# One program block for all four stages of an attention and experts layer, and another order of work at the beginning of stage one

**Profiler page.** One profiled execution on the slowest core, in us unless ns is written; L12 is line 12 of the kernel. 1 busy time (PEld: TensorE's weight loads), 2 busy tenths in 40 slices (PEclk: granted clock), 3 DMA queues, 4 the chain that ended last, 5 costly groups with the idle time before them and its releaser, 6 DMA issues. The chain is left out here.

```text
span 2024.7 us, 35431 instructions
## 1 busy us (share of the span) xinstructions
PE 1873.6 (93%) x10050; PEld 1557.3 (77%) x10050; DVE 1476.2 (73%) x2785; ACT 1145.8 (57%) x2414; POOL 691.5 (34%) x523
## 2 busy tenths in 40 slices
PE   4999989959999989999899999999997999978999
PEld 2678877847888878878778888788886889966777
DVE  6767777437877777888678787788876667655875
ACT  1345545236666657666567676667775677751221
POOL 1047721053111322110531114211103766738773
PEclk9999999979999999999999999999998999998999
DMA  5234323142131211221121212111314899967742
GB/s 205 100 115 125 115 98 109 51 127 58 44 88 40 55 48 48 74 63 38 49 53 50 82 38 61 45 53 27 100 32 151 292 319 310 311 215 242 269 164 93
DMA packets 139130, 230.52 MB, mean 114 GB/s; under 512 B 29921, under 2 KB 71009, under 8 KB 132456
## 3 DMA queue, kind: packets, MB, share of 16 engines
q1 hardware_dynamic: 63568, 141.41, 20.9%
q10 hardware_dynamic: 60568, 62.11, 10.2%
q0 software_dynamic: 14848, 25.26, 4.3%
HBM read 173.97 MB, written 67.31 MB: 119 GB/s over the span
## 5 line engine op out<-in xcount | busy, mean ns | idle before, releaser
L850 ACT ACTIVATE pt_hi<-p_tr 128x512 fp32r<-128x512 f32 (+3 forms) x640 | 342.4, 535 | 283.0 <-PE p_tr L1000 273.2
L932 DVE TENSOR_TENSOR pt_lo<-p_tr,pt_hi 128x512 fp32r<-128x512 f32 (+3 forms) x640 | 390.2, 610 | 121.4 <-ACT pt_hi L850 114.3
L836 ACT ACTIVATE prob<-p_s,row_min 128x512 f32<-128x512 f32 (+3 forms) x640 | 397.5, 621 | 83.6 <-DVE row_min L925 38.3
L1000 PE MATMUL p_tr<-cst,prob 128*128 128x128 f32 x2176 | 344.2, 273 | 6.9 <-issue 6.6
L1000 PEld LDWEIGHTS p_tr<-cst,prob 128*128 128x128 f32 x2176 | 271.2, 141 | 65.7 <-issue 7.6
L73 PE MATMUL p_o<-pt_hi,v_hi 128*128 128x512 f32 (+3 forms) x640 | 285.5, 446 | 36.5 <-DVE head_out L950 33.4
L764 POOL TENSOR_TENSOR q_hi<-pair_raw,cst 128x512 fp32r<-128x512 f32 x64 | 82.5, 1289 | 668.7 <-PE p_s L979 593.0
L908 DVE TENSOR_REDUCE chunk_min<-p_s 128x1 f32<-128x512 f32 (+1 forms) x384 | 251.6, 655 | 35.5 <-PE p_s L979 29.8
L977 PE MATMUL p_s<-k_hi,q_hi 128*128 128x512 f32 (+3 forms) x640 | 240.1, 375 | 24.8 <-POOL k_lo L767 14.1
L75 PE MATMUL p_o<-pt_hi,v_lo 128*128 128x512 f32 (+3 forms) x640 | 235.5, 368 | 0.0
L74 PE MATMUL p_o<-pt_lo,v_hi 128*128 128x512 f32 (+3 forms) x640 | 234.3, 366 | 0.0
(11 more groups left out here) (204 smaller groups left out, 3841.4 us busy)
## 6 DMA issues: line engine op xcount, KB each, us to landing
pair_raw<-in_wgu SPq DMA_DIRECT2D x32, 1024.0 KB, 7.7
qk_heads<-t SPq DMA_DIRECT2D x80, 256.0 KB, 2.5
pair_raw<-qk_heads SPq DMA_DIRECT2D x80, 256.0 KB, 3.3
inv_cols<-inverse_sums ACTq DMA_DIRECT2D x64, 256.0 KB, 3.2
o_heads<-head_out ACTq DMA_DIRECT2D x64, 256.0 KB, 2.4
pair_raw<-o_heads SPq DMA_DIRECT2D x16, 1024.0 KB, 5.9
dn_raw<-in_wdn ACTq DMA_DIRECT2D x30, 512.0 KB, 6.3
expert_rows<-rows_out ACTq DMA_DIRECT2D x32, 384.0 KB, 4.1
```

Source lines behind the costliest of these rows:

```text
L836: nc.scalar.activation(prob[:, at:at + w], p_s[:, m % SRING, 0:w], ACT.Exp, bias=row_min[:, row % NRING:row % NRING + 1], scale=-1.0, accu ...
L850: nc.scalar.activation(pt_hi[:, m % PRING, x:TG], p_t[:, m % TRING, x:TG], ACT.Copy)\
L932: v.tensor_tensor(pt_lo[:, m % PRING, x:TG], p_t[:, m % TRING, x:TG], pt_hi[:, m % PRING, x:TG].bitcast(F32), ALU.subtract).then_inc(pt_re ...
L1000: last = nc.tensor.transpose(p_t[:, m % TRING, i * P:(i + 1) * P], prob[:, at:at + P], ident)
```

**Starting point.**

| what | kernel before |
|---|---|
| median of three runs | 2023.84 us |
| the profiled execution: its own time, its span | 2026.52 us, 2024.7 us |
| busy: PE, PEld, DVE | 1873.6 us (93%), 1557.3 us (77%), 1476.2 us (73%) |
| busy: ACT, POOL | 1145.8 us (57%), 691.5 us (34%) |
| mean granted TensorE clock | 0.98 |
| granted clock from 430 to 460 us, and from 1540 to 1600 us | 0.83, 0.89 |
| PE busy in the first 30 us | 3.88 us |

**Task.**

```python
xn = layernorm(x)
# attention
q, k, v = xn @ Wq + bq, xn @ Wk + bk, xn @ Wv + bv      # q: 16 heads, k and v: 4
q, k = rope(q), rope(k)
wei = softmax(where(causal, q @ k.T / sqrt(16), -inf))   # each k, v head serves 4 q heads
s = (wei @ v) @ Wo + bo
# experts
scores = sqrt(softplus(xn @ gate_w.T))
idx = top_k(scores + bias, 6)
w = 1.5 * scores[idx] / sum(scores[idx])
pos = place of the token in its expert's queue           # at 192 and over: weight 0
yb = (silu(xb @ w_gate.T) * (xb @ w_up.T)) @ w_down.T    # per expert, xb: its tokens' rows
shared = clip(silu(xn @ sg.T) * (xn @ su.T), -10, 10) @ sd.T
out = x + s * silu(sum_k(w * yb) + shared)
```

**Patch.** All engines' programs of the four stages stand in one block, so that the barriers between stages go, and the counters' first credits are given at other places. Tiles of later stages (`bands`, `left`, `right`) take the place of stage one's, and transfers and splits for a stage are issued while the stage before it runs. `combine` uses four banks instead of two. In stage one the input arrives in two halves ahead of the constants; ScalarE and VectorE split the value weights, GpSimd makes the bias rows and splits the shared weights in four pieces; the six sums of the router's weights stand ahead of the wait for the positions. The diff is cut to its core; a line that was only indented is not shown.

```diff
 def project(nc, ins, d, keep, block):
-            sp.dma_start(cst[:, :], ins["cst"]).then_inc(const_loaded, 16)
-            for q in range(NG):
+            sp.dma_start(xn[:, 0:2, :], xv[:, 0:2, :]).then_inc(x_half_loaded, 16)
+            sp.dma_start(xn[:, 2:4, :], xv[:, 2:4, :]).then_inc(x_loaded[0], 16)
+            sp.dma_start(cst[:, :], ins["cst"]).then_inc(const_loaded, 16)
+            sp.dma_start(wv[:, :, :], ins["wv"]).then_inc(wv_loaded, 16)
+            for q in range(1, NG):
                 sp.dma_start(xn[:, 4 * q:4 * q + 4, :], xv[:, 4 * q:4 * q + 4, :]).then_inc(x_loaded[q], 16)
-                if q == 0:
-                    sp.dma_start(wv[:, :, :], ins["wv"]).then_inc(wv_loaded, 16)
...
         @block.gpsimd
-            pool.wait_ge(wv_loaded, 16)
-            nc.gpsimd.tensor_tensor(wv_hi.rearrange("p c (a b) -> p c a b", b=P), wv.rearrange("p c (a b) -> p c a b", b=P),
-                                    cst[:, C_ONES:C_ONES + P].unsqueeze(1).unsqueeze(1).to_broadcast([P, NC, C // P, P]),
-                                    ALU.mult).then_inc(wv_hi_ready, 1)
-            pool.wait_ge(wv_hi_ready, 1)
-            nc.gpsimd.tensor_tensor(wv_lo[:, :, :], wv[:, :, :], wv_hi[:, :, :].bitcast(F32), ALU.subtract).then_inc(wv_ready, 1)
+            pool.wait_ge(small_loaded, 48)
+            bias_rows(bv, top_row, bv_parts)
+            pool.wait_ge(xt_ready, NT)
+            pool.wait_ge(parts_ready, 1)
+            bias_rows(bo, top_row, bo_parts)
...
+            for c in range(NC):
+                one = slice(c, c + 1)
+                pool.wait_ge(rot_ready, 8 * c + 48)
+                nc.gpsimd.tensor_tensor(blocks(sgu_hi[:, one, :]), blocks(sgu[:, one, :]), ones.to_broadcast([P, 1, C // P, P]), ALU.mult)\
+                  .then_inc(shared_hi_ready, 1)
...
         @block.scalar
             deviation(0)
+            act.wait_ge(wv_loaded, 16)
+            nc.scalar.activation(wv_hi[:, :, :], wv[:, :, :], ACT.Copy).then_inc(wv_hi_ready, 1)
...
         @block.vector
+            def statistics(tiles):
+                for t in tiles:
+                    last = v.bn_stats(stats[:, t, :], xn[:, t, :])
+                return last
+            def rest_of_values(c):
+                v.tensor_tensor(wv_lo[:, c:c + 2, :], wv[:, c:c + 2, :], wv_hi[:, c:c + 2, :].bitcast(F32),
+                                ALU.subtract).then_inc(wv_ready, 1)
+            dve.wait_ge(x_half_loaded, 16)
+            statistics((0, 1))
+            dve.wait_ge(x_loaded[0], 16)
+            link(statistics((2, 3)))
             for q in range(NG):
-                dve.wait_ge(x_loaded[q], 16)
-                for t in range(4 * q, 4 * q + 4):
-                    last = v.bn_stats(stats[:, t, :], xn[:, t, :])
-                link(last)
...
+                    if t == 1:
+                        dve.wait_ge(wv_hi_ready, 1)
+                        rest_of_values(0)
+                    if 0 < q < NG - 1:
+                        dve.wait_ge(x_loaded[q + 1], 16)
+                        last = statistics((t + 4,))
                 if q == 0:
+                    rest_of_values(2)
...
-                    v.tensor_copy(bo_parts[:, :], bo[:, :])
-                    link(v.tensor_copy(bv_parts[:, :], bv[:, :]))
-                    for raw, hi in pairs:
-                        last = v.scalar_tensor_tensor(hi[:, :], hi[:, :].bitcast(F32), first, raw[:, :], ALU.mult, ALU.add)
-                    last.then_inc(parts_ready, 1)
...
         @block.tensor
             def values(t):
                 if t == 0:
-                    pe.wait_ge(wv_ready, 1)
-                    pe.wait_ge(parts_ready, 1)
+                    pe.wait_ge(wv_ready, 2)
...
+                if t == 0:
+                    pe.wait_ge(parts_ready, 1)
+                    pe.wait_ge(one_ready, 1)
                 nc.tensor.matmul(out, one_r[:, :], bv_parts[:, :], start=False, stop=True).then_inc(v_psum, 1)

 def attend(nc, ins, d, keep, block, early, parts, mlp):
+    q_hi, k_hi = keep["left"][:, :], keep["right"][:, 0:T]
+    q_lo, k_lo = band(2), band(3)
-        block = ctx.enter_context(nc.Block())
...
         @block.sync
+        sp.wait_ge(early["wv_ready"], 2)
+        for k in range(4):
+            sp.wait_ge(early["row_stored"][k], 16 * 4)
             with sp.Fori(0, KV) as j:
...
             for e in range(2):
-                sp.dma_start(gu_raw[:, e, :, :], ins["wgu"][e]).then_inc(weights_loaded, 16)
-            sp.wait_ge(weights_loaded, 32)
+            sp.dma_start(mlp["gu_raw"][:, e, :, :], ins["wgu"][e]).then_inc(mlp["gu_loaded"][e], 16)
+        sp.wait_ge(bank_filled, JU * KV - HU + UNITS[0])
+        for e in range(2):
+            sp.dma_start(mlp["dn_raw"][:, e, :, :], ins["wdn"][e]).then_inc(mlp["dn_loaded"][e], 16)
...
         @block.gpsimd
+        pool.wait_ge(early["turned"], 4 * ROPED)
+        pool.wait_ge(early["shared_ready"], NC + 1)
             with pool.Fori(0, KV) as j:
...
-            pool.wait_ge(rows_gathered, 64)
+        pool.wait_ge(scores_ready, JU * KV + SCORE_CREDIT)
+        for e in range(2):
+            whole = lambda m: m.rearrange("p c (u v) -> p (c u) v", v=P)
+            pool.wait_ge(mlp["gu_loaded"][e], 16)
+            nc.gpsimd.tensor_tensor(whole(mlp["gu_hi"][e]), whole(mlp["gu_raw"][:, e, :, :]),
+                                    ones.unsqueeze(1).to_broadcast([P, NC * 2 * I // P, P]), ALU.mult).then_inc(split_hi, 1)
+            pool.wait_ge(split_hi, 24 * KV + e + 1)
+            nc.gpsimd.tensor_tensor(mlp["gu_lo"][e], mlp["gu_raw"][:, e, :, :], mlp["gu_hi"][e].bitcast(F32),
+                                    ALU.subtract).then_inc(mlp["first_gu"], 1)
...
         @block.tensor
+            def first_tokens():
+                pe.wait_ge(exp_done, JU * KV + SRING)
+                mlp["turn_tokens"](pe, 0, 0)
+        pe.wait_ge(early["down_evicted"], NT)
             for_each_head(pe, head)

 def experts(nc, ins, d, keep, block, early, attention, mlp, mix):
         @block.sync
             for b in range(2):
-                sp.wait_ge(gu_ready, E + b + 1)
-                sp.dma_start(o_raw[:, b, :, :], d["o"][b]).then_inc(ahead_loaded, 16)
+            sp.wait_ge(gu_ready, E + b - 1)
+            sp.dma_start(mix["o_raw"][:, b, :, :], d["o"][b]).then_inc(mix["o_loaded"][b], 16)
...
         @block.scalar
-            step(E - 1, 1, False, False)
+        lows(E - 1, 1)
+        gate(E - 1, 1)
+        mix["round_heads"](act, 0, 0)
+        evict(E - 2, 0)
+        store(E - 2, 0)
+        mix["round_heads"](act, 1, 1)
             evict(E - 1, 1)
...
         @block.tensor
-            tokens(0, 0)
+        pe.wait_ge(mlp["first_gu"], 1)
             gate_up(0, 0)
-            tokens(1, 1)
+        mlp["turn_tokens"](pe, 1, 1)
+        pe.wait_ge(*attention["out_ready"])
+        pe.wait_ge(mlp["first_gu"], 2)

 def combine(nc, ins, d, keep, out, block, mlp, m):
+    BANKS = 4
+    p_s = keep["psum"][:, 2:2 + BANKS, :]
...
         @block.vector
+        def step(t, q, ahead):
+            if ahead:
+                rest_of_heads(t + 2, q % 2)
+            blend(t, q % 2)
+            if ahead:
+                next_slots(t + 2, q % 2)
+            finish(t, q % 2, q)
...
+        rest_of_heads(0, 0)
+        dve.wait_ge(mlp["dn_ready"], E + CR)
             for b in range(2):
                 v.memset(chosen[:, b, :, :], 0.0).then_inc(cleared, 1)
-            next_slots(0, 0)
-            next_slots(1, 1)
-            tile(0, 0, True)
-            with dve.Fori(0, NT // 2 - 2) as i:
-                tile(2 * i + 1, 1, True)
-                finish(2 * i, 0)
-                tile(2 * i + 2, 0, True)
-                finish(2 * i + 1, 1)
+            next_slots(b, b)
+        rest_of_heads(1, 1)
+        with dve.Fori(0, NT // BANKS - 1) as i:
+            for q in range(BANKS):
+                step(BANKS * i + q, q, True)
```

More of the change, by code:

```diff
@@ L43 @@
 ROPED = HEADS + KV
+UNITS = [4 * (r + 1) for r in range(NG)]
+BEFORE = [sum(UNITS[:r]) for r in range(NG)]
+HU = sum(UNITS)
+PRING, NRING = 4, 8
 C_ID, C_MASK, C_UPPER, C_ONES, C_ITEM, C_BASE = 0, 128, 256, 384, 512, 544
@@ L120, in project @@
         sdn_hi, sdn_lo = w_hi, w_lo
[L121 to L125, removed]
+        held = sb("held", [P, K, NT])
+        p_t, p_p, p_v = (keep["psum"][:, a:b, :] for a, b in ((0, 2), (2, 6), (6, 8)))
         ident = cst[:, C_ID:C_ID + P]
@@ L207, in _ @@
                 sp.wait_ge(rot_stored[u], 16 * (ROPED + 1))
[L208 to L212, removed]
         @block.gpsimd
@@ L395, in _ @@
-                    link(last)
[L396 to L399, removed]
-                        last = v.scalar_tensor_tensor(hi[:, :], hi[:, :].bitcast(F32), first, raw[:, :], ALU.mult, ALU.add)
-                    last.then_inc(parts_ready, 1)
+                    v.tensor_copy(one_r[:, :], cst[0:2, C_ONES:C_ONES + P]).then_inc(one_ready, 1)
@@ L610, in _, with attention_parts, attend @@
```

(241 more changed lines are left out.)

1231 lines of the change are left out of this document (534 added, 697 removed).

**Forecast.** The prediction took the matrix engine, busy 93% of the span, to set the pace, with only idle time at the start and seams to win: 12 + 12 + 7 + 19 + 5 - 4 = 51 us, so 1973 us, between 1958 and 1992.

**After the run.** Run time went up by 1.6%.

The changed kernel took 2058.28 us (median of four runs, 2056.33 to 2059.54) against 2025.89 us of the kernel before in the same comparison (2022.05 to 2029.07): a ratio of 1.016, with a 95% interval of 1.0138 to 1.0182. It is slower by 1.6%, where 1973 us had been forecast. Its profiled execution has a span of 2054.5 us, 29.8 us over the 2024.7 us of before.

A forecast was written before the change was run, and what follows sets the result against it.

The forecast's parts named there:

- the inner loops of the four stages are not changed: All four stages: the matrix engine, busy 93% of the span, sets the pace nearly everywhere; only its idle time can be won.
- four banks and the earlier heads save the second wait of the mix (6.7 us): Mix: four banks and the earlier rest of the heads remove a second wait of 6.7 us, within the 19 us gain.
- the beginning is worth 12 us: Start of stage one: first value product some 15 us sooner, counted as 12 because VectorE takes part of the split.
- the way from stage one to attention is worth 12 us: Stage one to attention: the 14.1 us wait for the key split shrinks, last eviction and table load remain; 12 us gained.
- the way from attention to the experts is worth 7 us: Attention to experts: waits of 4.6 and 3.4 us for the barrier and first weights; 7 us gained.
- that from the experts to the mix 12.3 us without the second wait: Experts to mix: part of a 19 us gain, from 20.5 us in all, of which 6.7 are the second wait.
- GpSimd's early splits cost 4 us by holding up VectorE's small operations: End of attention and shared MLP: GpSimd's early splits may hold up VectorE's small operations; minus 4 us.
- 5 us come back from the clock at the old stops: After each stop between stages the matrix engine runs at a lower granted clock; some 5 us come back.
- GpSimd blocking VectorE: Slower case, wherever early splits overlap VectorE: GpSimd blocks it; with the new wait order 50 us spent again, slower chance 0.03.
- The new order of waits lets one engine's queue hold up the next stage: Slower case, between stages: one engine's queue delays the next stage; with GpSimd's blocking 2035 us, slower chance 0.03.

**Why the prediction was wrong.**

The main cause of the slower kernel is one closed loop in the last stage, the mix. There the order of work makes every result wait for the heads of the tile after next, whose load of 7.3 us is issued only behind the store of the previous result. One turn takes 19.8 us in the trace, where the matrix engine needs 11.8 us for a tile. With this load alone issued one tile earlier the kernel took 1953.85 us instead of 2058.28; with VectorE's rest of the heads moved behind the result instead, 1964.33 us.

Point by point:

- That the inner loops of the four stages are not changed, so that the matrix engine goes on setting the pace in them: this is the step that failed. In the first three stages the matrix engine did go on setting the pace. In the mix the diff replaced the order "rest and blend of tile t + 1, then result of tile t" by "rest of tile t + 2, blend and result of tile t", and kept the load behind the store. I had read the new order as a gain of 6.7 us and not followed the load through it. The mix took 298 us instead of 199 us: 71.4 us more of idle matrix engine and 26.4 us more for the same products, at a granted clock of 0.86 instead of 0.97.
- That four banks and the earlier heads save the second wait of the mix (6.7 us): right in that this wait went. Its reason was the earlier heads, not the banks: with the earlier load, four banks and two took 1953.85 and 1955.27 us.
- That the beginning is worth 12 us: the first value product came 12.4 us sooner, and at the router's transposes the gain was 14.7 us. Two four-column operations of VectorE that stood beside GpSimd's split, 4.30 and 4.35 us before, now take 0.16 and 0.17 us, as forecast. What GpSimd still does there was not free, as the timeline of the changed kernel shows:

```profile
8.70 0.16 DVE L403 TENSOR_TENSOR tmp<-rstd 128x4 f32<-128x4 f32 x1
...
9.50 4.32 DVE L408 TENSOR_SCALAR xn<-xn,mv,rstd 128x512 f32<-128x512 f32 x4
9.68 1.26 POOL L227 TENSOR_TENSOR bv_parts<-bv_rows,cst 2x512 fp32r<-2x512 f32 x1 [8.78 <-DMA ebias<-in_ebias]
...
24.33 1.92 DVE L408 TENSOR_SCALAR xn<-xn,mv,rstd 128x512 f32<-128x512 f32 x4
```

  The same four operations take 4.32 us while GpSimd makes the bias rows, and 1.92 us later, when it does not. The first of the four, begun before GpSimd, took 0.55 us, the slowest 1.50 us.
- That the way from stage one to attention is worth 12 us: the wait of 14.1 us went altogether. A further 14.3 us were saved between the router and attention that I had not counted. Of these, 5.3 us are a wait for the rest of the query weights, and some 6 us, an estimate, a closer spacing of the products (the last section); the rest is not traced to one cause.
- That the way from attention to the experts is worth 7 us, and that from the experts to the mix 12.3 us without the second wait: they were 9.7 us (between the starts of attention's last product and the experts' first, 9.84 us before, 0.12 us after) and 13.2 us (less time from the experts' first product to the mix's).
- That GpSimd's early splits cost 4 us by holding up VectorE's small operations: no such cost was found. In the shared MLP some operations of VectorE were held beside them (a rounding of 512 columns took 1.40 us instead of 0.43), but the matrix engine did not wait for them. Attention took 2.7 us less than before. That is the sum of a gain and two losses. It was 7.3 us ahead, 6.6 of them within its first 22 us, where before the granted clock was 0.89 and the matrix engine waited 3.1 us for the rest of the values. It lost 1.2 us at its end, where it now also transposes the first expert's tokens (0.82 us), and 3.3 us between 1438 and 1448 us, before the splits of the experts' weights began (1463 us). What comes early there is a load, that of two experts' down weights, in the timeline of the changed kernel:

```profile
1435.21 0.81 SPq L806 DMA_DIRECT2D dn_raw<-in_wdn  x2
1435.28 0.35 ACTq L940 DMA_DIRECT2D inv_cols<-inverse_sums  x1
...
1441.33 0.50 PE L77 MATMUL banks<-pt_hi,bands 128*128 128x512 f32 x1 [1.90 <-DVE head_out L1018]
```

  The small transfer behind the two loads took 4.93 us, where the median of its kind is 3.2; VectorE and then the matrix engine waited for it (1.90 us), and from 1442 to 1446 us the granted clock was 0.57. The four variants of the changed kernel that were run have this load too and waited 1.8 to 1.9 us at the same place, the kernel before at most 0.4 us there. But no run leaves the early load out, so it is not shown to be the cause.
- That 5 us come back from the clock at the old stops: not measured apart, but not contradicted. Up to the mix the same 9266 matmuls kept the matrix engine busy for 1672.57 us instead of 1685.06; of these 12.5 us some 6 are the closer spacing, an estimate, and the rest is left for the clock and all else. What the forecast did not have is the clock that the new waits of the mix cost: with the load issued one tile earlier the same products were busy for 26.7 us less (188.24 instead of 214.95).

Together the time before the mix was forecast 44 us shorter and came out 68.7 us shorter, so the gains were undersized, and the time of the mix was forecast 6.7 us shorter and came out 98.5 us longer. So the closed loop alone turned the sign: with the load moved the kernel took 1953.85 us, below the whole range that was forecast. For a slower kernel the prediction had named two things together. GpSimd blocking VectorE was not it. "The new order of waits lets one engine's queue hold up the next stage" was nearer, but the queue held up its own stage, tile after tile. The 2035 us given for that case do not follow from its sum: 1973 us and 50 us spent again make 2023 us.

**What to carry to other kernels.**

When a diff moves one operation within a pipelined loop, follow one result around: which store, which load behind it, which engine's next instruction, and how many tiles later it comes back. Add up the durations of that circle and compare them with the pacing engine's time for a tile; a prefetch "two tiles ahead" is worth nothing if an in-order engine has to take it before it may finish the present tile. When a stage becomes slower with every engine less busy than before, look for such a circle in the chain of waits before any talk of contention, and move a single issue to test it. Gains at the seams of stages are read well from the waits of the profile, but they come once, where a loop takes its loss in nearly every tile (13 of 16 here).

**What the runs showed of the hardware that was not expected.**

**Who holds up whom.** VectorE's square of a four-column tile in SBUF took 4.30 us beside a 4.49 us pass of GpSimd, and 0.16 us without it. Beside the next pass a four-column `tensor_scalar` took 4.35 us, and 0.17 us without. These two are from the kernel before:

```profile
15.44 4.50 POOL L224 TENSOR_TENSOR wv_lo<-wv,wv_hi 128x2048 fp32r<-128x2048 f32 x1
15.61 4.35 DVE L371 TENSOR_SCALAR tmp<-tmp 128x4 f32<-128x4 f32 x1
```

In the last microseconds of attention of the changed kernel, four GpSimd passes of 4.6 us each did nothing of that kind. First two of the passes, then VectorE (groups from 1440 to 1489 us, busy time and mean in ns):

```profile
1463.30 4.61 POOL L888 TENSOR_TENSOR left<-pair_raw,cst 128x2048 fp32r<-128x2048 f32 x1 [61.19 <-PE banks L1044]
1467.98 4.58 POOL L891 TENSOR_TENSOR bands<-pair_raw,left 128x2048 fp32r<-128x2048 f32 x1
```

```profile
L1000 DVE TENSOR_TENSOR pt_lo<-banks,pt_hi 128x512 fp32r<-128x512 f32 (+3 forms) x35 | 21.5, 620 | 10.4 <-ACT pt_hi L919 10.3
...
L1010 DVE RECIPROCAL inv_sum<-row_sum 128x4 f32<-128x4 f32 x2 | 0.4, 178 | 0.1
```

The means of the kernel before in the same part of attention are 614 and 178 ns. In this stretch VectorE's operations have at most one input in SBUF. The Trainium skill, "SBUF — State Buffer", section "Who interferes with whom", says that a VectorE instruction with two SBUF inputs contends with a GpSimd instruction that reads SBUF, and that one with at most one SBUF input, outside its two-port modes, does not. By that rule the trace agrees for the square, which has both inputs in SBUF and is held, and for the rests with one input in PSUM, which are not. But the four-column `tensor_scalar` has one SBUF input and was held as long, and the four `tensor_scalar` operations at 9.50 us of the changed kernel were slow beside GpSimd too (4.32 us instead of 1.92); whether they ran in a two-port mode no row shows.

**The clock.** With waits ahead of 13 of 16 tiles (up to 8.8 us, from 1820 us on up to 7.0 us), the granted clock of the mix was 0.83 from 1850 to 1950 us, a mean between the levels of 1.2 and 2.4 GHz, and 1.00 in the same stage once the load was moved. The Trainium skill, "TensorE: Matmul & The Clock Gate", section "Loop structure matters more than you think", warns of a loop that waits for a transfer before every matmul, so that the matrix engine runs cold. Here the wait stands ahead of a group of 49 matmuls and not of every one, and the lower clock came all the same: in the mix the same 784 instructions were busy for 214.95 us with the waits and 188.24 us (783 of them on record) without.

**The spacing of the same matmuls.** At full clock and with no wait, 512-column products followed each other at one of two distances in the stretches that were looked at. In the products of queries and keys, 24 products take 5.60 us before and 5.44 us after, 0.70 and 0.68 us for three:

```profile
160.12 0.39 PE L73 MATMUL p_p<-xt_hi,w_hi 128*128 128x512 f32 x1
...
165.72 0.39 PE L73 MATMUL p_p<-xt_hi,w_hi 128*128 128x512 f32 x1
```

```profile
159.90 0.39 PE L77 MATMUL banks<-xt_hi,w_hi 128*128 128x512 f32 x1
...
165.34 0.39 PE L77 MATMUL banks<-xt_hi,w_hi 128*128 128x512 f32 x1
```

In the mix it is the other way round. Nine products take 2.04 us before (from 1920.10 us) and 2.10 us in the kernel with the earlier load (from 1819.95 us), and a tile takes 11.4 us (1917.27 to 1928.68 between two results) and 11.8 us, with PE busy throughout in both. For the 960 products of queries and keys (20 heads, 4 parts, 4 blocks, 3 passes) 0.02 us in three make some 6 us, an estimate from these rows. The change moved most tiles to other places in SBUF; whether that is the reason was not tried, and stays open.
